# The seam between scan and feed-forward re-ordered, and the first block's activations five steps behind their products

## The edit

- Scan, ScalarE and VectorE, last chunk's body: rounding the first two weight pieces and splitting off their low parts stand behind the modulation of g and its split, instead of ahead of them.
- Scan, TensorE: all four tiles of group 0 go ahead of the last chunk's output product; the first two tiles of group 1 follow it, then the last chunk's turn, then the other two.
- ScalarE and VectorE finish groups 0 and 1 in new functions (act_lead, dve_lead), with the last chunk's statistics, centring, modulation and split placed inside them. The down weights' first split moves from group 0 into group 1.
- GpSimd loads g for the first half in two parts, the first from within the scan after chunk 7, the second after chunk 13 (both were issued in chunk 14's body); it issues the last chunk's store of g and the first loads of the accumulator.
- dn_h and dn_l change places in memory with top, low and keep.
- Projection: in the first block ScalarE activates a convolved tile 5 steps behind its product (3 before; the last block had 5 and keeps it, the middle blocks 3). TensorE's order of the first turns, rows and columns is changed.

```diff
         def block_body(b, has_next):
-            lag = 3 if has_next else 5
+            lag = 5 if isinstance(b, int) else 3
...
         turn_first(1)
+        first_columns(0)
         first_row(1)
-        first_columns(0)
-        first_columns(1)
         turn_first(2)
         turn_first(3)
+        first_columns(1)
...
-            if isinstance(c, int) and c == NCH - 2:
-                for k in range(2):
-                    pool.wait_ge(sem(f"g_stored{k}"), 32 + 32 * (NCH // 4))
-                for k in range(2):
-                    load_g(pool, sem, 0, k, gT_dram, gT_h, gT_l)
...
-        over_chunks(pool, body)
+        body(1, 1, True, False, True)
+        for part in range(2):
+            with pool.Fori(part * 3, part * 3 + 3) as i:
+                body(i * 2 + 2, 0, True, True, True)
+                body(i * 2 + 3, 1, True, True, True)
+            for k in range(2):
+                pool.wait_ge(sem(f"g_stored{k}"), 32 + 32 * 2 * (part + 1))
+            load_g(pool, sem, 0, part, gT_dram, gT_h, gT_l)
+        body(NCH - 2, 0, True, True, True)
+        body(NCH - 1, 1, True, True, False)
         invert_rms(NCH - 1)
         invert(NCH - 1, 1)
+        lead["sums"](pool)
+        store_g(pool, NCH - 1, 1, "last_g_stored")
...
             if prev:
                 low_y(c - 1)
-            if not nxt:
-                lead["low"](dve, 0, 0)
-                lead["low"](dve, 0, 1)
...
             if prev2:
                 split_g(c - 2, r)
+            if not nxt:
+                lead["low"](dve, 0, 0)
+                lead["low"](dve, 0, 1)
...
         lead["hidden"](dve, 0, 0)
+        lead["low"](dve, 0, 3)
+        lead["hidden"](dve, 0, 1)
         split_g(NCH - 2, 0)
-        lead["low"](dve, 0, 3)
-        mean_square(NCH - 1)
-        finish(NCH - 1, 1)
-        deviation(NCH - 1, 1)
-        lead["down"](dve, 0, 4)
-        lead["hidden"](dve, 0, 1)
-        lead["down"](dve, 0, 5)
         lead["hidden"](dve, 0, 2)
-        split_g(NCH - 1, 1)
         lead["hidden"](dve, 0, 3)
+
+        def finish_last():
+            mean_square(NCH - 1)
+            finish(NCH - 1, 1)
+            deviation(NCH - 1, 1)
+
+        lead["groups"](dve, finish_last, lambda: split_g(NCH - 1, 1))
...
             if prev:
                 high_y(c - 1)
-            if not nxt:
-                lead["round"](act, 0, 0)
-                lead["round"](act, 0, 1)
...
             if prev2:
                 high_g(c - 2, r)
+            if not nxt:
+                lead["round"](act, 0, 0)
+                lead["round"](act, 0, 1)
...
         turn_x1(NCH - 2, 0)
+        for j in range(1, 4):
+            lead["tile"](pe, 0, 0, 0, j)
         project_out(NCH - 1, 1, False)
-        lead["tile"](pe, 0, 0, 0, 1)
-        lead["tile"](pe, 0, 0, 0, 2)
+        for j in range(2):
+            lead["tile"](pe, 1, 0, 1, j)
         pe.wait_ge(sem("g_made"), NCH - 1)
         turn_x1(NCH - 1, 1)
-        lead["tile"](pe, 0, 0, 0, 3)
+        for j in range(2, 4):
+            lead["tile"](pe, 1, 0, 1, j)
...
+    def act_group(act, n, following=None, behind_first=None, behind_second=None):
+        for j in range(4):
+            silu(act, n, j)
+            if j == 0 and behind_first is not None:
+                behind_first()
+            if j >= 1:
+                magnitude(act, n, j - 1)
+                if following is not None:
+                    round_gu(act, following, j - 1)
+            if j == 1 and behind_second is not None:
+                behind_second()
+        magnitude(act, n, 3)
+        if following is not None:
+            round_gu(act, following, 3)
+        high_kept(act, n)
+
+    def act_lead(act, behind_first, behind_second):
+        for j in range(1, 4):
+            silu(act, 0, j)
+            magnitude(act, 0, j)
+        high_kept(act, 0)
+        act_group(act, 1, 1, behind_first, behind_second)
...
+    def end_group(dve, n, before=None, behind=None):
+        compare(dve, n)
+        if behind is not None:
+            behind()
+        select(dve, n, 0)
+        if before is not None:
+            add_down(dve, *before, (0,))
+        for j in range(1, 4):
+            select(dve, n, j)
+            low_kept(dve, n, j - 1)
+        low_kept(dve, n, 3)
+        if before is not None:
+            add_down(dve, *before, (1, 2, 3))
...
+    def dve_lead(dve, behind_compare, behind_second):
+        end_group(dve, 0, behind=behind_compare)
+        dve_group(dve, 1, following=1, before=(0, 0, 0), down_of=0, behind_second=behind_second)
...
         pe.wait_ge(sem("g_made"), NCH)
-        with pe.Fori(0, NN - 1) as N:
+        down(0, 0, 0)
+        gate_up(2, 1, 0)
+        down(1, 0, 1)
+        with pe.Fori(1, NN - 1) as N:
```

More of the change, by code:

```diff
@@ L172, in _ @@
                 project["gpsimd"](pool)
-                scan["gpsimd"](pool)
+                scan["gpsimd"](pool, lead["gpsimd"])
                 ffn["gpsimd"](pool)
@@ L1064, in over_chunks, with store_g @@
         body(NCH - 1, 1, True, True, False)
+    def store_g(eng, c, r, done=None):
+        eng.wait_ge(sem("g_low"), c + 1)
+        eng.dma_start(one(gT_dram[0], c), g_h[:, r, :].bitcast(F32)).then_inc(sem(done or f"g_stored{r}"), 16)
+        eng.dma_start(one(gT_dram[1], c), g_l[:, r, :].bitcast(F32)).then_inc(sem(done or f"g_stored{r}"), 16)
     def sync(sp, lead):
@@ L1072, in sync @@
             load_x(sp, c_, c_)
[L1074 to L1077, removed]
         def store_x1(c, r):
@@ L1093, in body @@
             if prev2:
-                store_g(c - 2, r)
+                store_g(sp, c - 2, r)
             if second:
@@ L1111, in sync, with gpsimd @@
         store_x1(NCH - 1, 1)
-        store_g(NCH - 2, 0)
-        store_g(NCH - 1, 1)
-    def gpsimd(pool):
+        store_g(sp, NCH - 2, 0)
+    def gpsimd(pool, lead):
         def pick_columns(c, r):
@@ L1412, in scalar, with modulate_last @@
         modulate_g(NCH - 2, 0)
-        high_g(NCH - 2, 0)
         lead["round"](act, 0, 3)
         lead["magnitude"](act, 0, 0)
[L1416 to L1424, removed]
+        high_g(NCH - 2, 0)
+        def modulate_last():
+            modulate_g(NCH - 1, 1)
+            high_g(NCH - 1, 1)
+        lead["groups"](act, lambda: centre(NCH - 1, 1), modulate_last)
     def tensor(pe, lead):
@@ L1638, in ffn_stage @@
     first = put("first", [P, 2, TB], BF16)
-    put = shelf(over, spaces["state"], spaces["y"])
+    dn_s = over("dn_s", [P, 2, D], spaces["segw"])
+    put = shelf(over, spaces["y"], spaces["M"])
     dn_h = put("dn_h", [P, 4, D], F32R)
     dn_l = put("dn_l", [P, 4, D], F32R)
-    dn_s = over("dn_s", [P, 2, D], spaces["segw"])
-    put = shelf(over, spaces["y"], spaces["M"])
+    put = shelf(over, spaces["state"], spaces["y"])
     top = put("top", [P, 2, TB])
@@ L1673, in sync, with load_acc, first_sums @@
         sp.wait_ge(sem("end_stored"), 16 * TT)
+    def load_acc(pool, h, g):
+        rows = slice(h * HT + g * TT, h * HT + (g + 1) * TT)
+        pool.dma_start(acc[:, g * TT:(g + 1) * TT, :], x1_dram[rows, :, :].rearrange("t p n -> p t n"))\
+            .then_inc(sem(f"acc_loaded{g}"), 16)
+    def first_sums(pool):
+        pool.wait_ge(sem("out_ready"), NCH)
+        for r in range(2):
+            pool.wait_ge(sem(f"x1_stored{r}"), 16 + 16 * NCH // 2)
+        for g in range(2):
+            load_acc(pool, 0, g)
     def gpsimd(pool):
[L1676 to L1679, removed]
         def store(h, g):
@@ L1685, in store @@
                 .then_inc(sem(f"out_stored{g}"), 16)
-        pool.wait_ge(sem("out_ready"), NCH)
         for r in range(2):
[L1689 to L1693, removed]
+            pool.wait_ge(sem(f"g_stored{r}"), 32 + 32 * (NCH // 2 - r))
+        pool.wait_ge(sem("last_g_stored"), 32)
         for g in range(2):
@@ L1699, in gpsimd @@
             pool.wait_ge(sem(f"out_stored{g}"), 16)
-            load_acc(1, g)
+            load_acc(pool, 1, g)
         store(1, 0)
@@ L1724, in magnitude, with high_kept @@
         act.activation(mag[:, j, :], hid[:, j, :], ACT.Abs).then_inc(sem("mag_made"), 1)
-    def scalar(act):
[L1727 to L1746, removed]
+    def high_kept(act, n):
+        for j in range(4):
+            act.wait_ge(sem("kept"), n * 4 + j + 1)
+            act.wait_ge(sem("down_ready"), n * 4 + DOWN0)
+            act.activation(hs_h[:, j, :], hid[:, j, :], ACT.Copy).then_inc(sem("hs_high"), 1)
+    def act_group(act, n, following=None, behind_first=None, behind_second=None):
+        for j in range(4):
+            silu(act, n, j)
[17 more added lines that the diff above has]
+        act_group(act, 1, 1, behind_first, behind_second)
+    def scalar(act):
         with act.Fori(1, NN - 1) as N:
[L1748 to L1751, removed]
+            act_group(act, N * 2)
+            act_group(act, N * 2 + 1, N + 1)
+        act_group(act, LAST - 1)
+        act_group(act, LAST)
     def low_gu(dve, N, p):
@@ L1784, in first_counts @@
```

(85 more changed lines are left out.)

## The program it belongs to

```python
mod = (_silu(L0_c) @ L0_wmod).reshape(L0_c.shape[0], 6, 1, -1)
sa, ca, ga, sb, cb, gb = (mod[:, 0], mod[:, 1], mod[:, 2], mod[:, 3], mod[:, 4], mod[:, 5])
...
h = _layernorm(x, axis=-1) * (1 + ca) + sa
x = x + ga * _L0_attn_ref(h, ...)      # zxbcdt = u @ in_proj_w.T; conv + silu; scan; y * silu(z); rms norm; @ out_proj_w.T
h = _layernorm(x, axis=-1) * (1 + cb) + sb
x = x + gb * _L0_ffn_ref(h, L0_ffn_w_gate, L0_ffn_w_up, L0_ffn_w_down)
...
h = jax.nn.silu(jnp.einsum('bsh,hi->bsi', x, w_gate)) * jnp.einsum('bsh,hi->bsi', x, w_up)
h_sparse = _sparsify_2to4(h)           # of each 4 neighbours the 2 largest in magnitude stay
return jnp.einsum('bsi,ih->bsh', h_sparse, w_down)
```

## The kernel as it stood

| | us |
|---|---|
| median of 3 runs | 1058.26 (1057.78 to 1058.87) |
| the profiled execution's own time | 1057.75 |
| its span in the profile | 1056.1 |
| TensorE busy in the span | 1002.9 (95%) |
| VectorE busy | 735.4 (70%) |
| ScalarE busy | 426.4 (40%) |
| GpSimd busy | 138.9 (13%) |

### Its profile

How to read it: one execution, slowest core, us unless ns; L and a number is a source line. 1 busy time by engine, 2 the same in 40 slices (tenths; PEclk the granted TensorE clock), 3 DMA queues, 4 the chain that set the end, 5 groups by cost and what they waited for, 6 DMA issues and landing times.

```text
span 1056.1 us, 14790 instructions
## 1 busy us (share of the span) xinstructions
PE 1002.9 (95%) x4873; PEld 796.9 (75%) x4873; DVE 735.4 (70%) x1141; ACT 426.4 (40%) x783; POOL 138.9 (13%) x177
## 2 busy tenths in 40 slices
PE   5989999998899999996998999999999999999998
PEld 3757888886676676674777888888888888888886
DVE  5955949495878778776565487574866747667466
ACT  3442535367566566565433222222322323223220
POOL 1100040001443543542110000000010000000000
PEclk8999999999999999999898999999999999999999
DMA  7761453225434334435652012031350502103002
GB/s 255 230 196 50 119 175 105 70 67 169 152 122 169 130 124 169 140 122 198 203 187 80 1 40 79 0 119 27 101 192 37 199 0 65 54 0 99 0 1 80
DMA packets 74767, 114.26 MB, mean 108 GB/s; under 512 B 5104, under 2 KB 46064, under 8 KB 74736
## 3 DMA queue, kind: packets, MB, share of 16 engines
q1 hardware_dynamic: 66176, 88.71, 25.4%
q0 software_dynamic: 8560, 25.17, 7.3%
HBM read 78.20 MB, written 35.65 MB: 108 GB/s over the span
## 4 chain that ended last, share of the span: by engine, by line
PE 68%; issue 15%; DVE 6%; POOL 6%; DMA 2%; ACT 2%; SPq 0%; POOLq 0%; DVEq 0%; ACTq 0%
PE ps L91 22%; PE ps L93 22%; PE ps L92 22%; DVE conv L490 2%; POOL xdl L1147 2%; POOL faded L1154 1%; POOL rstd_s L1130 1%; DMA ffn_raw<-w_gu 1%; DMA wm<-w_mod 1%; POOL segw L1119 1%; DVE win_l L513 1%; POOL offset L1127 1%; DVE conv L486 0%; DMA xz<-xz_scratch 0%; DVE stats L217 0%
## 5 line engine op out<-in xcount | busy, mean ns | idle before, releaser
L91 PE MATMUL ps<-gT_h,gu_h 128*128 128x512 f32 x512 | 200.7, 392 | 3.5 <-DVE hid L1778 3.5
L93 PE MATMUL ps<-gT_h,gu_l 128*128 128x512 f32 x512 | 200.2, 391 | 0.0
L92 PE MATMUL ps<-gT_l,gu_h 128*128 128x512 f32 x512 | 200.1, 391 | 0.0
L1778 DVE TENSOR_TENSOR hid<-sg,ps 128x512 f32<-128x512 f32 x64 | 43.8, 686 | 141.1 <-PE ps L93 91.8
L91 PE MATMUL ps<-hT_h,win_h 128*128 128x512 f32 (+1 forms) x288 | 116.1, 403 | 0.1
L91 PEld LDWEIGHTS ps<-gT_h,gu_h 128*128 128x128 f32 x512 | 96.8, 189 | 24.3 <-DVE hid L1778 4.0
L93 PE MATMUL ps<-hT_h,win_l 128*128 128x512 f32 (+1 forms) x288 | 112.9, 392 | 0.0
L92 PE MATMUL ps<-hT_l,win_h 128*128 128x512 f32 (+1 forms) x288 | 112.7, 391 | 0.0
L92 PEld LDWEIGHTS ps<-gT_l,gu_h 128*128 128x128 f32 x512 | 96.8, 189 | 20.1
L93 PEld LDWEIGHTS ps<-gT_h,gu_l 128*128 128x128 f32 x512 | 96.7, 189 | 20.2
L1731 ACT ACTIVATE hs_h<-hid 128x512 fp32r<-128x512 f32 x64 | 39.6, 630 | 169.1 <-DVE hid L1813 92.9
(11 more groups left out here) (227 smaller groups left out, 1741.0 us busy)
## 6 DMA issues: line engine op xcount, KB each, us to landing
xz_scratch<-stage SPq DMA_DIRECT2D x72, 256.0 KB, 2.2
ffn_raw<-w_gu SPq DMA_DIRECT2D x32, 512.0 KB, 3.3
xz<-xz_scratch SPq DMA_DIRECT2D x15, 640.0 KB, 4.5
ffn_raw<-w_down SPq DMA_DIRECT2D x16, 512.0 KB, 4.0
xz<-xz_scratch SPq DMA_DIRECT2D x15, 512.0 KB, 3.6
win_raw<-w_in SPq DMA_DIRECT2D x8, 580.0 KB, 6.5
wm<-w_mod POOLq DMA_DIRECT2D x4, 1024.0 KB, 6.6
xres<-x SPq DMA_DIRECT2D x16, 256.0 KB, 3.0
```

What stands on the lines that cost most here:

```text
L91: pe.matmul(out, lh, rh, start=(start and i == 0), stop=False)
L92: pe.matmul(out, lh, rl, start=False, stop=False)
L93: last = pe.matmul(out, ll, rh, start=False, stop=(stop and i == n - 1))
L1778: dve.tensor_tensor(hid[:, j, :], sg[:, j % 2, :], up_bank[j % 2], ALU.mult).then_inc(sem("hid_made"), 1)
```

## Expected

TensorE, busy 95% of the span, was taken to set the time. Gains of 9.6 + 5.4 + 0.5 less 0.5 us gave 15.0, rounded down to 14.5: predicted 1043.8 us, range 1039.0 to 1049.5.

## Timing with the edit

Change in run time: -1.3%.

| | before | after |
|---|---|---|
| median, us | 1058.02 (1057.30 to 1058.87) | 1044.36 (1043.82 to 1044.77) |
| span of the profiled execution, us | 1056.1 | 1042.5 |

After to before is 0.987, 95% interval 0.9853 to 0.9887: 13.7 us faster. The forecast was 1043.8 us, range 1039.0 to 1049.5.

The account below looks back on a forecast made before the run.

Parts of the forecast that it names:

- The first hole: Seam of scan and feed-forward: rounding behind g's modulation starts the output product 7.2 us sooner; with 2.4 us of clock, 9.6 us.
- The clock behind the first hole: The 40 us after the first hole: granted clock 0.93; without the long idle 2.4 us comes back, within the 9.6 us.
- The second hole: Seam, TensorE's 3.5 us wait on VectorE's chain: output product's 5.7 us under it leaves at most 0.5 us; gain 5.4 us.
- The longer lag in the first block: Projection's first block: TensorE idles 4.5 us in 30 us, ScalarE and VectorE not full, so little returns: 0.5 us gain.
- The first turns and columns: Start of the projection: TensorE's reordered first turns were called neutral, counted as no gain or loss.
- The cost in the scan and of VectorE's backlog: Issuing the g load inside the scan, and VectorE's fuller queue after the seam, were to cost 0.5 us.
- rounding down: Total gain cut from 15.0 to 14.5 us because VectorE's backlog may reopen a short wait in the second group.

## Review

### Why the prediction was right

The main cause: the kernel is 13.7 us faster (1044.36 us against 1058.02 us) because two holes in TensorE's work at the seam between scan and feed-forward closed. They gave back 16.0 us, idle time and the slow clock behind it, and about 2.3 us of that was lost again ahead of the seam. The lengths of stretches are from one profiled execution of each kernel. The times of the kernels agree with them: the order on ScalarE, put into the old kernel alone, gave 7.3 us between the medians, and the place of TensorE's output product, put back alone in the new kernel, cost 7.2 us. The new order on VectorE in the first two groups, the place of the down operands in memory and GpSimd's issue of the last store were not tried by themselves.

- **The first hole: 9.6 us forecast, 9.64 us measured** (from the turn of chunk 13 to that of chunk 14, 26.63 us before, 16.99 us after). ScalarE used to wait for two weight pieces and round them before it modulated g, and TensorE waited 9.27 us for g. Now it waits 2.11 us. With the rounding moved behind the modulation alone, the kernel before took 1050.94 us beside 1058.25 us and this stretch 18.08 us, which is 8.55 of the 9.64 us. The rest fits the earlier g load: without it the first gate and up tile waited 1.03 us for g. With the g load moved alone the hole was still 6.47 us and the time was unchanged (ratio 1.0006, 0.9988 to 1.0025). That forecast and measurement agree to 0.1 us is partly luck: with only the projection changed, and the seam as before, the wait was 7.34 us and the stretch 24.76 us, so the old hole itself differs by 1.9 us between two traces. The Trainium skill ("TensorE: Matmul & The Clock Gate", "Architectural detail: the array is 16× 32×32, not 1× 128×128") states that ScalarE's and VectorE's queues are strict first in, first out; the traces agree, as the modulation began only as the second rounding ended, at 501.70 us before and at 502.81 us with the load moved alone.
- **The clock behind the first hole: 2.4 us forecast, as part of the 9.6.** The granted clock was 0.93 over the 40 us that followed and is now 1.00. The stretch fell by 9.64 us and the wait in it by 7.16 us; the other 2.5 us are mostly the clock, as the first eight matmuls behind the wait took 5.28 us before and take 2.87 us now. This step held.
- **The second hole: 5.4 us forecast, 6.33 us measured** (from the turn of chunk 14 to the first down product, 51.18 us before, 44.85 us after). The step was that the last output product lies under VectorE's end of group 0. With only that product put back ahead of the tiles, the kernel took 1051.56 us (ratio to before 0.9941, against 0.987), 5.61 us of wait and a clock of 0.77 came back, and the stretch took 52.07 us. The 0.9 us beyond the forecast lie within what the clock does by itself: in two more traces with the same wait of 3.5 us the clock fell later, and the stretch took 50.16 and 50.19 us, against which the new one is 5.3 us shorter. The forecast left 0.5 us of wait; there is none, though barely: TensorE comes to the third tile of group 1 just behind the turn of 546.13 us, and the hidden tile that it needs is finished at 546.34 us.
- **The longer lag in the first block (ScalarE activates 5 steps behind the product, 3 before): 0.5 us forecast, 0.94 us measured** from its first product to the fourth later row; with lag 3 put back into the new kernel that stretch was 1.16 us longer. The four traces with lag 5 have 62.3 to 63.2 us here, the four with lag 3 have 63.3 to 63.8 us. The size was a little low and the sign right. It is too small to be seen in the time of the kernel (ratio to before 0.9868 with lag 3, 0.987 with lag 5).
- **The first turns and columns: forecast as neutral. This step failed.** From the first row to the first projection product 12.57 us pass, 9.60 us before: +2.97 us. All four traces with the new order have 12.4 to 13.8 us, all four with the old one 9.6 to 10.8 us. The prediction put this term at nothing and gave no reason. The activations of the first block need the second row and its columns too. The new order puts the second row behind the first columns, it starts at 16.02 us in place of 13.88 us, and the second columns come behind two more turns, so the first activation starts at 20.81 us in place of 17.85 us. A part of the loss is clock: the second row took 1.93 us in all four traces with the new order, and 1.06, 1.07, 1.62 and 1.94 us in the four with the old one. Whether the order itself keeps the clock low there is not shown. With the old order in the new kernel the projection started 3.5 us sooner, but the time was the same (1045.08 us, ratio to before 0.9881): two spells of slow clock, at 250 to 280 us and at 494 to 503 us, took it back. The mean granted clock was 0.992 or 0.993 in all four runs of that kernel and 0.997 in three of four of the new one, so the profiled run is no exception; whether the shift of the start brings these spells or chance does is not settled.
- **The cost in the scan and of VectorE's backlog: 0.5 us forecast, and 0.5 us more by rounding down; neither was there.** The stretch up to the turn of chunk 13 took 410.03 us in place of 410.14, the one behind the first down product 485.0 in place of 484.9. These amounts stood where the loss at the start was: the total was right to 0.6 us partly because a loss of about 3 us that I had not seen was met by 0.9 us too little at the second hole, 0.4 us too little in the first block and 1.1 us of costs that did not come.

Not settled: the projection part of the change alone, though its first product comes late, did not slow the kernel (1056.97 us beside 1058.51, ratio 0.9984, 0.9967 to 1.0001). With the old order put back in the new kernel the time was the same too. So the loss of about 3 us stands in the traces' first stretch, and no run shows it in the time of the kernel.

### What to carry to other kernels

On an engine that works in program order, look at what stands ahead of the instruction that TensorE waits for: work that waits for a transfer and isn't needed yet belongs behind it, and this was worth more (8.6 us of the stretch, and 7.3 us in time) than making the transfer sooner (at most 3.7 us of the stretch, and nothing in time). Where a fixed chain on VectorE ends a group, put independent products of TensorE under it, and count the clock that the idle time costs as well as the idle time. For a start-up sequence list all inputs of the first consumer before you call a new order neutral: what is last there sets the start, not how full TensorE looks.

### What the runs showed of the hardware

The same short wait does not always cost clock. Behind the wait of 2.1 us at 494 to 503 us the granted clock stayed at 1.00 in the kernel after, and fell to 0.81 with only the first turns put back; the stretch took 16.99 and 18.59 us. With the first turns put back the matmuls followed each other at 0.43 us, as at the 1.2 GHz level, and later at 0.23 us. Of the five traces with this wait the clock fell behind it in two. At 250 to 280 us, where TensorE waits 2.4 us once and up to 2.7 us a second time, five of the eight traces had a clock of about 0.9 and took 412.3 to 413.1 us from the fourth row to the turn of chunk 13; the three with a clock of 1.00 took 410.0 to 410.1 us. The Trainium skill ("TensorE: Matmul & The Clock Gate", Part 1) states that the hardware's look at TensorE's activity runs free of the kernel, so that the point of change varies; the differing outcome of the same wait agrees with it, and no run here shows the alignment itself.

The spread of the times fits this: with lag 3 in the first block three runs lay at 1042.0 to 1042.7 us with a mean clock of 0.997, and three at 1047.6 to 1050.2 us with 0.990 to 0.995. How much of that gap these waits make is not shown. A change of 1 to 3 us upstream was seen in the marks of the trace and not in the medians.

The recorded clock is not to be trusted at the start of a trace. In two of the eight (the projection part alone, and lag 3 put back) it is 1.00 over the first 26 us, while the eight matmuls of the second row took 1.93 us there, as at the slow level, against 1.07 us at the fast one.
